# Attention pipeline and last experts in one block, loads in parts, list entries read two slots at a time, expert weights sent for by ScalarE

### What does this kernel compute?

```python
x = _layernorm(x + _L0_attn_ref(x, ...))             # differential self-attention, 8 heads
x = _layernorm(x + _L0_xattn_ref(x, ctx, ctx, ...))  # cross-attention, 16 heads
x = _layernorm(x + _L0_ffn_ref(x, ...))              # 8 experts of 128 x 128, top 2
x = _layernorm(x + _L1_attn_ref(x, ...))             # attention along the batch axis, 16 heads of 64
x = _layernorm(x + _L1_xattn_ref(x, ctx, ...))       # linear of x, plus the context's sum
x = _layernorm(x + _L1_ffn_ref(x, ...))

def _L1_ffn_ref(x, gamma, beta, router_w, W1, W2):   # the last experts
    xn = (x - mu) * rsqrt(var + EPS) * gamma + beta
    w, idx = top_k(softmax(einsum('btd,ed->bte', xn, router_w) / 1.5), 2)     # 8 experts
    h = silu(einsum('btd,edf->betf', xn, W1))                                 # 128 -> 512
    y = einsum('betf,efd->betd', h, W2)                                       # 512 -> 128
    return einsum('bte,betd->btd', wdense, y) + x
```

### Which lines change?

- `xt` is loaded in four parts, and the first block starts with the first of them; `ct` and `late` are loaded in six parts each, the second weights and the zeros in parts too, each part once the attention has reached a given tile. The zeros come from `rows`, cleared by GpSimd, instead of a tile cleared by VectorE.
- `last_experts` no longer opens a block: it returns one function for each engine, which `sequence_linear` calls at the end of that engine's work. Its tiles share memory with those of earlier stages.
- VectorE and GpSimd take the choosing and counting of experts in another order within a step.
- Two slots' experts and areas are packed into one integer; one register load serves two slots, and the engine unpacks it by `%` and `//`.
- The first weights of a slot are sent for on ScalarE's queue, after the slot's activation four slots before; SyncE sends for the rows alone.

```diff
-        block.sync(background)
+        block.sync(lambda sp: background(sp, lambda t: sp.wait_ge(scores_done, t + 1)))
...
+                if 0 < t < NT and t % XT_TILES == 0:
+                    pe.wait_ge(c["xt_loaded"][t // XT_TILES], 16)
...
-        xg, xk, ka = sb("xg", [P, 2, P]), sb("xk", [P, 2, P]), sb("ka", [P, 2, H1, P])
+        xg, xk, ka = sb("xg", [P, 2, P]), sb("xk", [P, 2, P]), wide[0]
...
-        u = sb("u", [P, 2, H1, P])
+        u = wide[1]
...
+            pe.wait_ge(picked_ready, NT)
+            last["tensor"](pe)
...
+                if t == 0:
+                    dve.wait_ge(*c["filled"])
...
-            in_steps(NT, (-3, rows_out), (-1, statistics), (1, context_out), (1, softmax), (2, form_out), (-2, linear_out), (0, weighted_out),
-                     (-3, last_residual), (-1, scaling), (1, residual), (1, sums), (-2, moments_lin), (-4, pick), (-3, choose), (1, probs_t), (-3, masks))
+            in_steps(NT, (-3, rows_out), (-4, choose), (-4, masks), (-1, statistics), (1, context_out), (1, softmax), (2, form_out),
+                     (-2, linear_out), (0, weighted_out), (-3, last_residual), (-1, scaling), (1, residual), (1, sums), (-2, moments_lin),
+                     (-4, pick), (1, probs_t))
+            dve.wait_ge(z_ready, 2 * NT)
+            last["vector"](dve)
...
+            last["scalar"](act)
+
+        block.sync(last["sync"])
...
+                    pool.wait_ge(*c["filled"])
...
-                if t == 0:
-                    pool.wait_ge(filled[0], filled[1])
...
-            in_steps(NT, (-1, keep_residual), (3, tokens), (3, tables), (1, normalise), (-3, counts), (-4, scatter))
-        return ps_n
-
-
-def last_experts(nc, banks, ps_n, w, w1_dram, prepared, sorted_dram, x_res, ranked, results, out_dram, yout, c):
-
-
-
-
-
-
-    with ExitStack() as ctx:
+            in_steps(NT, (-4, counts), (-1, keep_residual), (3, tokens), (3, tables), (1, normalise), (-4, scatter))
+            last["gpsimd"](pool)
...
-        w1, hid = sb("w1", [P, RW, FF]), sb("hid", [P, 2, NF, P])
+        w1, hid = w["ring"][:, 0:RW * FF].rearrange("p (r f) -> p r f", r=RW), sb("hid", [P, 2, NF, P])
...
-        taken = sb("taken", [P, NT, 2, P])
-        part_sum, y = sb("part_sum", [P, NT, P]), sb("y", [P, NT, P])
+        taken = wide[0][:].rearrange("p a h d -> p (a h) d").rearrange("p (t k) d -> p t k d", k=2)
+        part_sum, y = wide[1][:, 0], wide[1][:, 1]
...
-        block = ctx.enter_context(nc.Block())
+        EX, MANY, TILES, LOW, GAP, END, PAST, OWNERF, OVER, OWNER, OVERF, AREA, PLACE, PLACES = range(1, 15)
+        ONE = SORTED_TILES.bit_length() + (NE - 1).bit_length()
...
-        @block.sync
-        def _(sp):
-            sp.wait_ge(step, AREA)
-            sp.wait_ge(c["scattered"], 16 * 2 * NT)
-
-            def rows_in(t):
+        def unpacked(engine, t):
+
+            if t == SLOTS - 1:
+                both = engine.value_load(place[0:1, t:t + 1], min_val=0, max_val=NE * SORTED_TILES - 1)
+                return [(both % NE, both // NE)]
+            both = engine.value_load(places[0:1, t // 2:t // 2 + 1], min_val=0, max_val=2 ** ONE * NE * SORTED_TILES - 1)
+            first, second = both % 2 ** ONE, both // 2 ** ONE
+            return [(first % NE, first // NE), (second % NE, second // NE)]
+
+        def sync(sp):
+            sp.wait_ge(step, PLACES)
+
+            def rows_in(t, at):
                 if t >= RX:
                     sp.wait_ge(xst_done, t - RX + 1)
                     sp.wait_ge(target_ready, t - RX + 1)
-                at = sp.value_load(area[0:1, t:t + 1], min_val=0, max_val=NE * AREA_TILES + SPARE_TILES - 1)
                 src = sorted_dram.rearrange("(a p) d -> a p d", p=P)[bass.ds(at, 1)].rearrange("a p d -> p (a d)")
                 sp.dma_start(xs[:, t % RX, :], src).then_inc(xs_in[t % RX], 16)
 
-            def weights_in(t):
-                if t >= RW:
-                    sp.wait_ge(hid_done, t - RW + 1)
-                e = sp.value_load(owner[0:1, t:t + 1], min_val=0, max_val=NE - 1)
-                sp.dma_start(w1[:, t % RW, :], w1_dram[bass.ds(e, 1)].rearrange("e p f -> p (e f)")).then_inc(w1_in[t % RW], 16)
-
-            in_steps(SLOTS, (2, rows_in), (0, weights_in))
+            sp.wait_ge(c["scattered"], 16 * 2 * NT)
+            for t in range(0, SLOTS, 2):
+                for n, (e, at) in enumerate(unpacked(nc.sync, t)):
+                    rows_in(t + n, at)
...
-            pe.wait_ge(step, OWNER)
+            pe.wait_ge(step, PLACES)
...
+            held = []
+
             def output(t):
-                e = nc.tensor.value_load(owner[0:1, t:t + 1], min_val=0, max_val=NE - 1)
+                if t % 2 == 0:
+                    held[:] = [e for e, at in unpacked(nc.tensor, t)]
+                e = held[t % 2]
...
+            act.wait_ge(step, PLACES)
+            held = []
+
+            def weights_in(t):
+
+                if t < SLOTS:
+                    if t % 2 == 0:
+                        held[:] = [e for e, at in unpacked(nc.scalar, t)]
+                    act.dma_start(w1[:, t % RW, :], w1_dram[bass.ds(held[t % 2], 1)].rearrange("e p f -> p (e f)")).then_inc(w1_in[t % RW], 16)
+
+            for t in range(RW):
+                weights_in(t)
             for t in range(SLOTS):
                 act.wait_ge(hid_done, t + 1)
                 till(act, out_done, t - 1)
                 nc.scalar.activation(hid[:, t % 2].rearrange("p f s -> p (f s)"), ps_h[t % 2][:], ACT.Silu).then_inc(silu_ready, 1)
+                weights_in(t + RW)
...
+            dve.wait_ge(step, AREA)
+            nc.vector.scalar_tensor_tensor(place[:], area[:], float(NE), owner[:], ALU.mult, ALU.add).then_inc(step, 1)
+            dve.wait_ge(step, PLACE)
+            nc.vector.scalar_tensor_tensor(places[:], place[:, 1::2], float(2 ** ONE), place[:, 0:SLOTS - 1:2], ALU.mult, ALU.add).then_inc(step, 1)
...
-        zeros = sb("zeros", [P, SORTED_TILES // ZERO_PARTS * (P + 2)])
-        sorted_dram = nc.dram_tensor("sorted", (SORTED_TILES * P, P + 2), F32, kind="Internal").ap()
+        LATE_PARTS = 6
+        rows, x_w2 = sb("rows", [P, NT, P + 2]), sb("last_w2", [P, NE, NF, P])
+        prepared = ctx.enter_context(nc.semaphore("prepared"))
+        xt_loaded = [ctx.enter_context(nc.semaphore(f"xt_loaded{n}")) for n in range(NT // XT_TILES)]
+        sorted_dram = nc.dram_tensor("sorted", (2 ** SORTED_TILES.bit_length() * P, P + 2), F32, kind="Internal").ap()
...
-                sp.dma_start(xt_a[:], a["xt"]).then_inc(loaded, 16)
-                sp.wait_ge(loaded, 32)
+                for n in range(NT // XT_TILES):
+                    part = slice(XT_TILES * P * n, XT_TILES * P * (n + 1))
+                    sp.dma_start(xt_a[:, part], a["xt"][:, part]).then_inc(xt_loaded[n], 16)
+                sp.wait_ge(loaded, 16)
+                sp.wait_ge(xt_loaded[0], 16)
 
             @block.vector
             def _(dve):
-                dve.wait_ge(loaded, 32)
+                dve.wait_ge(loaded, 16)
 
                 nc.vector.memset(ones3[:], 1.0)
-                nc.vector.memset(zeros[:], 0.0).then_inc(zeroed, 1)
...
+            @block.gpsimd
+            def _(pool):
+                nc.gpsimd.memset(rows[:], 0.0).then_inc(zeroed, 1)
+
+        def load_late(sp, reached):
 
             sp.dma_start(res_a[:], a["x"].rearrange("(t p) d -> p t d", p=P)).then_inc(x_loaded, 16)
-            sp.dma_start(ct[:], a["ct"]).then_inc(loaded_late, 16)
-            sp.dma_start(packed["late"][:], a["late"]).then_inc(loaded_late, 16)
+            for n in range(LATE_PARTS):
+                reached(1 + n)
+                for tile, src in ((ct, a["ct"]), (packed["late"], a["late"])):
+                    columns = src.shape[1]
+                    part = slice(columns * n // LATE_PARTS, columns * (n + 1) // LATE_PARTS)
+                    sp.dma_start(tile[:, part], src[:, part]).then_inc(loaded_late, 16)
             sp.wait_ge(split, 6)
             for k in range(3):
                 sp.dma_start(eb3[k:k + 1, :], short[k][:]).then_inc(loaded_late, 16)
+            for e in range(NE):
+                reached(1 + LATE_PARTS + e // 2)
+                sp.dma_start(x_w2[:, e], a["w2"][e].rearrange("(f p) d -> p f d", p=P)).then_inc(prepared, 16)
             sp.wait_ge(zeroed, 1)
-            sp.dma_start(sorted_dram.rearrange("(p n r) d -> p n (r d)", p=P, n=ZERO_PARTS),
-                         zeros[:].unsqueeze(1).broadcast_to([P, ZERO_PARTS, zeros.shape[1]])).then_inc(filled, 16)
+            for n in range(ZERO_PARTS):
+                reached(5 + LATE_PARTS + n)
+                sp.dma_start(sorted_dram[0:SORTED_TILES * P, :].rearrange("(p n r) d -> p n (r d)", p=P, n=ZERO_PARTS)[:, n, :],
+                             rows[:].rearrange("p t d -> p (t d)")[:, 0:SORTED_TILES // ZERO_PARTS * (P + 2)]).then_inc(filled, 16)
...
```

(80 more changed lines are left out.)

### Where does the old version spend its time?

How to read it: one execution, slowest core, us unless ns; L and a number is a source line. 1 busy time by engine, 2 the same in 40 slices (tenths; PEclk the granted TensorE clock), 3 DMA queues, 4 the chain that set the end, 5 groups by cost and what they waited for, 6 DMA issues and landing times. The chain is left out here.

```text
span 575.5 us, 16884 instructions
## 1 busy us (share of the span) xinstructions
PE 479.5 (83%) x5722; PEld 377.7 (66%) x5722; DVE 364.0 (63%) x1122; ACT 279.6 (49%) x699; POOL 215.7 (37%) x348
## 2 busy tenths in 40 slices
PE   1988999999987999869999999999971298889900
PEld 1667787888865444457888788788751198888900
DVE  2556888878853888845577787787862333333344
ACT  1557999888864544424254453553531122222203
POOL 0324666665422122222113434344345034334323
PEclk9988999999986999959999999999995599999965
DMA  3994000000003200000000000000001266666442
GB/s 129 398 413 187 3 5 3 3 5 4 3 3 85 63 1 0 0 1 1 2 1 2 20 10 11 20 13 15 16 18 37 61 169 178 175 169 172 144 160 73
DMA packets 24798, 39.87 MB, mean 69 GB/s; under 512 B 3232, under 2 KB 16416, under 8 KB 24336
## 3 DMA queue, kind: packets, MB, share of 16 engines
q1 hardware_dynamic: 21392, 33.64, 18.4%
q0 software_dynamic: 2272, 4.67, 2.4%
q10 hardware_dynamic: 1056, 0.52, 0.3%
HBM read 24.12 MB, written 14.70 MB: 67 GB/s over the span
## 5 line engine op out<-in xcount | busy, mean ns | idle before, releaser
L773 PE MATMUL bank<-seq_xg,fold_form 128*128 128x128 f32 x512 | 70.2, 284 | 1.4 <-POOL seq_xg L1037 1.2
L773 PEld LDWEIGHTS bank<-seq_xg,fold_form 128*128 128x128 f32 x512 | 64.6, 199 | 6.0 <-issue 4.4
L1286 POOL DMA_INDIRECT results<-ffn_ys,ffn_target x39 | 37.3, 957 | 68.5 <-DVE ffn_ys L1256 68.2
L833 PE MATMUL bank<-fold_mix,seq_u 128*128 128x128 f32 x512 | 60.8, 277 | 0.0
L1204 ACT ACTIVATE ffn_hid<-bank 128x512 f32<-128x512 f32 x39 | 23.3, 598 | 73.9 <-PE bank L1181 73.9
L833 PEld LDWEIGHTS bank<-fold_mix,seq_u 128*128 128x128 f32 x512 | 58.4, 192 | 0.0
L1181 PE MATMUL bank<-ffn_xst,ffn_w 128*128 128x128 f32 x312 | 45.2, 290 | 11.3 <-DMA ffn_w<-in_w 10.2
L1181 PEld LDWEIGHTS bank<-ffn_xst,ffn_w 128*128 128x128 f32 x312 | 39.5, 198 | 15.6 <-DMA ffn_w<-in_w 15.4
L1248 DVE TENSOR_SCALAR ffn_xst<-bank,late 128x128 f32<-128x128 f32 x39 | 16.0, 410 | 48.3 <-PE bank L1174 48.3
L299 DVE TENSOR_REDUCE pair_top<-bank 128x16 f32<-128x1024 f32 x32 | 38.5, 1203 | 6.9 <-PE bank L195 6.9
L1189 PE MATMUL bank<-last_w,ffn_hid 128*128 x312 | 41.9, 278 | 0.1
(11 more groups left out here) (218 smaller groups left out, 1037.7 us busy)
## 6 DMA issues: line engine op xcount, KB each, us to landing
ffn_w<-in_w SPq DMA_DIRECT2D x39, 256.0 KB, 2.8
sorted<-zeros SPq DMA_DIRECT2D x1, 8775.0 KB, 35.6
late<-in_late SPq DMA_DIRECT2D x1, 3451.5 KB, 14.0
ffn_xs<-sorted SPq DMA_DIRECT2D x39, 65.0 KB, 2.3
last_w<-in_w SPq DMA_DIRECT2D x8, 256.0 KB, 4.7
ffn_taken<-results SPq DMA_DIRECT2D x8, 256.0 KB, 4.4
xt_a<-in_xt SPq DMA_DIRECT2D x1, 1024.0 KB, 6.2
ct<-in_ct SPq DMA_DIRECT2D x1, 1024.0 KB, 8.3
```

The lines of the kernel that those rows point to most:

```text
L773: last = nc.tensor.matmul(ps_a[n % 2][:, P * j:P * (j + 1)], w["form"][:, 4 * n + j, :], xg[:, t % 2], start=True, stop=True)
L833: last = nc.tensor.matmul(ps_y, u[:, t % 2, h, :], w["mix"][:, h, :], start=h == 0, stop=h == H1 - 1)
L1286: nc.gpsimd.indirect_dma_start(results, bass.IndirectOffsetOnAxis(target[:, t:t + 1], axis=0), ys[:, t % RY], None).then_inc(ys_sent[t % R ...
```

### What were the times without the change?

| | us |
|---|---|
| time, median of 3 (lowest, highest) | 580.84 (577.34, 581.31) |
| the profiled execution: its time, its span | 577.3, 575.5 |
| `early` (415 KB): issue to landing | 3.1 |
| `xt` (1024 KB): issue to landing | 6.2 |
| `late` (3451.5 KB) and zeros (8775 KB): issue to landing | 14.0 and 35.6 |
| TensorE busy in 470 to 560 us | 70.26 of 90 |

### Did it help?

Change in run time: -5.0%.

The kernel takes 550.74 us (549.09 to 553.73) beside 580.57 us before: ratio 0.950, 95% interval 0.945 to 0.956. The profiled execution took 551.0 us with a span of 549.2 us; the one of before was the fastest of its four, so the two spans lie 26.3 us apart and the medians 29.8.

| reached | before, us | after, us | gained so far |
|---|---|---|---|
| first matmul | 11.0 | 6.4 | 4.6 |
| last output projection of the pair attention | 174.5 | 160.4 | 14.1 |
| last mix of heads in the attention pipeline | 426.5 | 416.6 | 9.9 |
| last count of experts | 438.3 | 432.0 | 6.3 |
| last scatter of rows | 442.6 | 434.6 | 8.0 |

The account below looks back on a forecast made before the run. It took crowded loads, the old block's close before the last experts, and SyncE's issuing plus late weights in the slots as the bounds. Gains of 3, 5, 9 and 10 us, together 27, gave 553 us, range 543 to 565.

Parts of the forecast that it names:

- start: Kernel start: matmuls wait for only a quarter of xt and VectorE's big memset is gone; 3 us gained, an estimate.
- parts of the loads: Bulk loads: some 30 us are crowded, slowing TensorE; all the difference would be 8.5 us, 5 taken since zero writes follow.
- one block: Turn to last experts: VectorE's 7.81 us idle goes, weights and rows use two queues; scatters' landing still awaited; 9 us gained.
- slots: Expert stage: 39 slots go from SyncE's 2.27 us towards TensorE's 1.89; 14.8 us possible, 10 us taken.
- an even loss: Bulk loads: 83 matmuls in 5 us with DMA engines full against 116 idle, over 30 us: 8.5 us.
- the lower clock of the first slots: Expert stage: first slots run at the lower clock, one of two reasons for taking 10 us instead of 14.8.
- late weights: Expert stage: some weights still land late, the other reason for taking 10 us instead of 14.8.
- The feared slowdown: Expert stage: ScalarE's unpacking and issuing cost 2.1 us per slot, slots grow 17 us, end 586 us; chance of slower 0.02.

### Why was the prediction right on the time, and where its terms were off?

The main cause, measured: the kernel went from 580.57 to 550.74 us because TensorE stopped waiting in three places: for nothing that the profile shows while the bulk loads filled the DMA engines, at the turn to the last experts, and in the slots for weights that SyncE sent for too late. Queueing the parts of the loads all at once takes the kernel back to 562.81 us (12.1 us); giving the slots' first weights back to SyncE with a register load for every transfer takes it to 562.33 us (11.6 us); giving the last experts their own block takes it to 555.21 us (4.5 us). Together 28.2 of the 29.8 us. That is not an exact split: the run with all parts queued at once also has in its backlog 2 MB of second weights that the kernel before loaded later, and no run takes back the earlier start alone.

**The forecast time.** It said 553 us, 543 to 565, from four terms of 3 (start), 5 (parts of the loads), 9 (one block) and 10 us (slots), 27 in all. The trace shows 26.3 us between the spans: 14.1 up to the end of the first two layers' attention, 4.9 at the turn to the last experts, 11.0 in the slots and 0.4 behind them, less 4.2 between (rounded). The sum held by luck: one term was 6 us too small and another 4 us too large.

**Start and parted loads, forecast 8 us together: mis-sized, 14.1 us by the trace.** The prediction read the lower count of matmuls under full DMA engines (83 in 5 us instead of 116) as an even loss of 8.5 us in 30, took 5 of it, and counted 3 us for the earlier start beside it. The first matmul came 4.6 us earlier and the first two layers' attention ended 14.1 us earlier. What the start alone gives stays open: with all parts queued at once the first matmul still came at 5.7 us, and yet the attention ended at 173.8 us, as late as the 174.5 us before. What the trace shows in place of an even loss is stalls. With a full backlog of loads TensorE stood still twice for 1.6 and 2.5 us in the kernel before, and four times for 1.0 to 3.3 us with the parts queued at once, four of the six in the middle of equal matmuls; with paced loads no such wait came to more than 0.8 us. After the 3.3 us stall, which ended at 38.6 us, the granted clock was 0.50 from 40 to 45 us; the prediction left this second cost out. Each of the six stalls ended 2.1 to 2.7 us after a packet of instructions among the packets of data; in the kernel before, the page counts 48 such packets of 0.79 MB in all, 16 KB each. Others pass without a stall. The Trainium skill, "Runtime: NRT & Kernel Launch", Instruction fetch mechanics, says that a sequencer fetches instructions in 16 KiB blocks over a DMA queue of its own and that the cost of crossing a block is mostly hidden. The trace agrees on the size of the packets; if they are what TensorE waited for, the cost was not hidden while the engines were full. That the backlog is the cause is shown by the run that only lifted the pacing; that it acts through the instruction packets is inferred from their times.

**One block, forecast 9 us: mis-sized, 4.5 to 5.5 us.** The prediction took as gain the 7.81 us for which VectorE idled until the old block closed, and added the second queue. But the rows must wait for the last scatter in any case (in the kernel after it starts at 434.64 us, and the first rows are sent for at 438.11), and only what the closing block and VectorE's list of the slots' experts and areas took beyond that was on the path. From the last mix of heads to the first expert matmul it took 30.8 us before, 25.9 us after, and 31.4 us with the block put back, which made the kernel 4.5 us slower. The new order of choosing and counting experts, which the prediction did not price, put each count behind the scatters of the tile before it: 15.4 us from last mix to last count instead of 11.9 with the old order. It cost the end nothing measurable (548.84 us with the old order, within the interval): with the old order the last scatter came 16.3 us after the last mix instead of 18.0, but the rows then took 4.4 us to TensorE's first transpose instead of 3.3. Why they took longer was not tested.

**The slots, forecast 10 us of 14.8: right in size, 11.0 us,** 90.0 to 79.0 us from the first expert matmul to the end of the last. Of its two reasons for less than 14.8 us one holds, the lower clock of the first slots (2.04 us for the first product after the change, 1.06 later); late weights, the other, no longer occur. That SyncE's issuing set the slots is shown: with the weights back on SyncE and a load for every transfer, they took 89.7 us again. The prediction did not see that the shared register loads alone would do: with the weights still on SyncE and one register load for two slots the kernel takes 551.32 us, and with the weights on ScalarE and a load for every slot 549.28 us, neither of them distinguishable from the 550.74 us of the kernel with both. A transfer cost SyncE 0.65 to 0.71 us without a register load before it and 1.09 to 1.14 us with one, and TensorE needs 1.9 us per slot. The Trainium skill, "DMA: Bandwidth & Descriptors", Issuing engines are not separate DMA queues, says that starting transfers from several engines saves only the sequencer's time to start them, usually small beside the transfer. The trace agrees that nothing else was saved: the weights landed in a median of 3.5 us after the change, 2.8 before. But here the sequencer's time was the limit, and it was worth 11.6 us, by the run that gave it back.

**The feared slowdown**, 586 us, was that ScalarE would need 2.7 us per slot for unpacking, issuing and its activation. It did not: the slots run at 1.89 to 1.98 us with its queue in use.

**Between the attention and the last mix** the profiled run gives back 4.2 us of the 14.1. The same stretch took 252.0 us before and 256.2 after, but 252.8 to 254.6 in the six runs that each undo one thing. From the start of the last `fold_form` matmul to the last mix of heads the granted clock was 0.92 in the profiled run after, and 1.00 before and with the block put back. So 1.6 to 3.4 of the 4.2 us belong to that one execution; the cause of the rest was not isolated.

### What carries over to other kernels?

Background loads are not free because nothing waits for their data: give each part a moment at which it may start, so that the DMA engines are never full for tens of microseconds, and look for an engine that is idle, even in the middle of a group of equal instructions, with nothing that it waits for. Where one sequencer issues two transfers per tile, add up its steps, register loads included, against the busiest engine's pace; one cut that brings it below that pace is all that is needed. A barrier's idle time is worth only what the slowest wait behind it leaves: trace the next consumer's last input before counting it.

### What did the runs show of the hardware that was not expected?

- Under a full DMA load TensorE stopped six times in two kernels for 1.0 to 3.3 us with nothing to wait for that the profile shows, and went on 2.1 to 2.7 us after a 16 KB packet of instructions. The granted clock was 0.50 (1.2 GHz) between 40 and 45 us, after a stop that ended at 38.6 us.
- A SyncE transfer took 0.65 to 0.71 us of its sequencer, and a register load with its use added about 0.4 us.
- At the faster pace of the slots expert weights and rows took longer to land: medians of 3.5 and 3.2 us with two queues and 3.2 and 2.7 with SyncE's alone, instead of 2.8 and 2.3 before. In the steady slots TensorE waited for none of them; four weight buffers were enough.
